# Loads and folded weights of two stages moved into the stage before, mixing unrolled, and all results of the last stage kept on chip

## The diff under test

q and k of attention's first chunk, the mask edge and the identity are loaded during the projection, into buffers that live through both stages; some projection weights share the space of an output buffer for that, and the projection has 3 in place of 4 operand buffers. The folding of the output weight (l2o, kv2l, cproj) is done at the projection's end. The rows y and x of mixing's first chunk are loaded near the end of attention. The dispatch rows are zeroed by nine stores spread over attention. In attention's first steps the shift rows of chunk 0 are written before chunks 2 and 3 are loaded. Mixing runs 16 written-out steps in place of a loop, and its router weight is split after the first chunk's norm. The last stage has 16 result buffers in place of two, and GpSimd computes one of the four row tiles of each chunk.

```diff
+class FirstChunk:
+    def __init__(self, nc, ctx):
+        s = Scope(nc, ctx, "first")
+        self.q = s.sb("q", [98, HG, CH], F32R)
+        self.k = s.sb("k", [98, HG, CH], F32R)
+        self.edge = s.sb("edge", [P, CH])
+        self.loaded = s.sem("loaded")
+def load_qk(sp, d, n, q, k, done):
+    g, c = divmod(n, NC)
+    src = d["qk"].rearrange("s c f (j p) n -> s c f p j n", p=L)
+    for dst, f in ((q[0:L], 0), (q[L:2 * L], 0), (q[2 * L:3 * L], 1), (k[0:L], 2), (k[L:2 * L], 3), (k[2 * L:3 * L], 2)):
+        sp.dma_start(dst.bitcast(F32), src[g, c, f]).then_inc(done, 16)
...
-    OPS = 4
+    OPS = 3
...
+                if c == UNITS - 2 * G:
+                    sp.wait_ge(parts_out[0], 16)
+                    load_qk(sp, d, 0, first.q, first.k, first.loaded)
...
-            for c in range(UNITS - LAG, UNITS):
-                finish(c)
+            pe.wait_ge(mix_fold_in, 6 * 16)
+            pe.wait_ge(roped, 4 * (UNITS - 1))
+            nc.tensor.matmul(lat[0][0][0:64, 0:64], l2o[:], kv2l[:], start=True, stop=True)
+            nc.tensor.matmul(lat[0][0][0:64, 64:65], l2o[:], kv2l_b[:], start=True, stop=True).then_inc(folded, 1)
+            finish(UNITS - 2)
+            pe.wait_ge(roped, 4 * UNITS)
+            pe.wait_ge(weights_done, WV_SPLIT + 2)
...
+            last.then_inc(folded, 1)
+            finish(UNITS - 1)
...
@@ def attend(nc, a, d, kept, first):
+            def empty(i):
+                if i < E:
+                    sp.dma_start(disp_rows[i], empty_rows[:].rearrange("p r c -> p (r c)")).then_inc(disp_zeroed, 16)
+                else:
+                    sp.dma_start(more_rows, empty_rows[:, :, 0:C]).then_inc(disp_zeroed, 16)
+            def first_rows():
+                for i in range(2):
+                    sp.wait_ge(y_out[i], 16 * G * NC // 2)
+                sp.dma_start(kept.yr[:], d["y"][0, 0]).then_inc(kept.rows_in[0], 16)
+                sp.dma_start(kept.xr[:], x_src[0]).then_inc(kept.rows_in[0], 16)
             load(0)
-            sp.dma_start(edge[:], a["edge"]).then_inc(edge_in, 16)
-            sp.dma_start(ident[:], a["ident"]).then_inc(late_in, 16)
+            load(1)
             sp.dma_start(b_v[:], a["b_v"]).then_inc(late_in, 16)
-            for c in range(1, NC):
-                load(c)
-            put_next = store_next = 0
+            sp.dma_start(empty_ids[:], a["empty_ids"]).then_inc(late_in, 16)
+            put_shift(0)
+            load(2)
+            load(3)
+            put_next, store_next = 1, 0
...
+                if h == HG * FIRST_STEP[chunk_of(SLOTS - 2, 0)]:
+                    first_rows()
+                if empty_next < EMPTY and h == HG * FIRST_STEP[chunk_of(2 + empty_next, 0)]:
+                    empty(empty_next)
+                    empty_next += 1
...
@@ def mix_and_route(nc, a, d, kept, early):
-            step((0, 0))
-            with engine.Fori(0, BODIES) as it:
-                for r in range(1, ROUND + 1):
-                    step((it, r))
-            for c in range(BODIES * ROUND + 1, NCH):
+            for c in range(NCH):
                 step((0, c))
...
             deviation((0, 0))
             norm((0, 0), range(TT))
-            run_steps(act, step)
+            ready(act, consts_in, 16 * len(loads))
+            nc.scalar.activation(rw1_high[:], rw1[:], ACT.Copy).then_inc(rw1_split, 1)
+            run_steps(step)
...
@@ def normalize(nc, d, out):
+    MINE = TT - 1
+        result = sb("result", [P, NCH, TT, C])
-        result = sb("result", [P, SUBS, TT, C])
...
+            for ci in range(NCH):
+                pool.wait_ge(norm_ready, ci + 1)
+                nc.gpsimd.tensor_scalar(result[:, ci, MINE], z[:, ci, MINE], rstd[:, ci, MINE:MINE + 1],
+                                        shift[:, ci, MINE:MINE + 1], ALU.mult, ALU.add).then_inc(pool_result, 1)
...
-                if ci >= SUBS:
-                    act.wait_ge(stored[ci % SUBS], 16 * (ci // SUBS))
-                for t in range(TT):
+                for t in range(MINE):
```

More of the change, by code:

```diff
@@ L58, in sem, with open_rows, __init__, project_heads @@
         return self.ctx.enter_context(self.nc.semaphore(f"{self.stage}_{name}"))
-def project_heads(nc, a, d):
+class Carried:
+    def __init__(self, nc, ctx):
+        s = Scope(nc, ctx, "kept", side="right")
+        self.ident = s.sb("ident", [P, P])
+        self.w_out = s.sb("w_out", [P, KC, C])
+        self.b_out = s.sb("b_out", [P, C])
+        self.consts_in = s.sem("consts_in")
+        self.rows_in = [s.sem(f"rows_in{i}") for i in range(2)]
+    def open_rows(self, nc, ctx):
+        s = Scope(nc, ctx, "kept", side="right")
+        self.yr = s.sb("yr", [P, TT, C])
+        self.xr = s.sb("xr", [P, TT, C])
+class FirstChunk:
+    def __init__(self, nc, ctx):
+        s = Scope(nc, ctx, "first")
[8 more added lines that the diff above has]
+        sp.dma_start(dst.bitcast(F32), src[g, c, f]).then_inc(done, 16)
+def project_heads(nc, a, d, kept, first):
     UNITS = B * NC * G
@@ L175, in _ @@
             load(1)
+            nc.gpsimd.memset(first.k[3 * L:3 * L + 2].bitcast(F32), 1.0).then_inc(v_filled, 1)
+            pool.wait_ge(v_filled, 1)
+            nc.gpsimd.memset(ones[:], 1.0).then_inc(v_filled, 1)
+            pool.wait_ge(v_filled, 2)
             nc.gpsimd.memset(v_tok[:, :, :, :, HD + 1:L], 0.0).then_inc(v_filled, 1)
@@ L199, in _ @@
             sp.dma_start(sin[:], a["sin"]).then_inc(tables_in, 16)
-            sp.dma_start(wv[:], a["wv_t"].rearrange("(k p) n -> p k n", p=P)).then_inc(wv_in, 16)
+            sp.dma_start(wv, a["wv_t"].rearrange("(k p) n -> p k n", p=P)).then_inc(wv_in, 16)
+            for dst, src in ((l2o[:], a["l2o"]), (kv2l[:], a["kv2l"]), (kv2l_b[:], a["kv2l_b"]), (l2o_b[:], a["l2o_b"]),
+                             (cproj[:], a["cproj_t"].rearrange("(g r) n -> r g n", r=64)), (cproj_b[:], a["cproj_b"])):
+                sp.dma_start(dst, src).then_inc(mix_fold_in, 16)
+            sp.dma_start(first.edge[:], a["edge"]).then_inc(kept.consts_in, 16)
+            sp.dma_start(kept.ident[:], a["ident"]).then_inc(kept.consts_in, 16)
             def store_v(n):
                 b, chunk = divmod(n, NC)
-                sp.wait_ge(v_filled, 2)
+                sp.wait_ge(v_filled, 4)
                 sp.wait_ge(v_copied, 2 * (n + 1))
@@ L243, in _ @@
             pe.wait_ge(weights_done, SCALED)
-            nc.tensor.matmul(fin_k[:, 0:P], rot[:, 0], wqk_scaled[:], start=True, stop=True).then_inc(folded, 1)
+            nc.tensor.matmul(fin_k[:, 0:P], rot[:, 0], wqk_scaled, start=True, stop=True).then_inc(folded, 1)
             def product(out, terms):
@@ L298, in _ @@
                     values(c // G)
-            for c in range(UNITS - LAG, UNITS):
-                finish(c)
+            pe.wait_ge(mix_fold_in, 6 * 16)
[5 more added lines that the diff above has]
+            pe.wait_ge(weights_done, WV_SPLIT + 2)
+            for g in range(G):
+                half = 64 * (g % 2)
+                nc.tensor.matmul(lat[0][1][half:half + 64, g // 2 * C:(g // 2 + 1) * C], head_map[:], cproj[:, g],
+                                 start=True, stop=True)
+            for g in range(G):
+                last = nc.tensor.matmul(lat[1][0][:, 0:C], bias_col[:], cproj[:, g], start=(g == 0), stop=(g == G - 1))
+            last.then_inc(folded, 1)
+            finish(UNITS - 1)
         @block.scalar
@@ L417, in _ @@
                     dve.wait_ge(wv_in, 16)
-                    nc.vector.tensor_copy(wv_high[:], wv[:]).then_inc(weights_done, 1)
+                    nc.vector.tensor_copy(wv_high[:], wv).then_inc(weights_done, 1)
                     dve.wait_ge(weights_done, WV_HIGH)
-                    nc.vector.tensor_tensor(wv_low[:], wv[:], wv_high[:].bitcast(F32), ALU.subtract).then_inc(weights_done, 1)
+                    nc.vector.tensor_tensor(wv_low[:], wv, wv_high[:].bitcast(F32), ALU.subtract).then_inc(weights_done, 1)
             low_k(UNITS - LAG - 1)
[L422 to L425, removed]
+            dve.wait_ge(folded, WQK_ROTATED + 1)
+            dve.wait_ge(mix_fold_in, 6 * 16)
+            dve.wait_ge(v_filled, 2)
+            nc.vector.tensor_copy(head_map[:], lat[0][0][0:64, 0:64]).then_inc(weights_done, 1)
+            nc.vector.tensor_scalar(bias_col[:], ones[:], lat[0][0][0:64, 64:65], l2o_b[:], ALU.mult, ALU.add).then_inc(weights_done, 1)
+            add_k(UNITS - 2)
+            low_q(UNITS - 2)
+            low_k(UNITS - 2)
+            dve.wait_ge(folded, WQK_ROTATED + 2)
+            nc.vector.tensor_copy(kept.w_out[:].rearrange("p k n -> p (k n)"), lat[0][1][:])
+            nc.vector.tensor_tensor(kept.b_out[:], lat[1][0][:, 0:C], cproj_b[:], ALU.add).then_inc(weights_done, 1)
+            add_k(UNITS - 1)
+            low_q(UNITS - 1)
+            low_k(UNITS - 1)
 KS = [(s, c, kt) for s in range(SLOTS) for c in range(NC) for kt in range(TT * (c + 1))]
@@ L599, with attend @@
 ORDER = Order()
-def attend(nc, a, d):
```

(118 more changed lines are left out.)

263 lines of the change are left out of this document (113 added, 150 removed).

## The computation

```python
qkv = x @ c_attn_w.T + c_attn_b                      # 16 heads of 16
q_lat, k_lat, v_lat = q @ q2l_w.T + q2l_b, k @ kv2l_w.T + kv2l_b, v @ kv2l_w.T + kv2l_b   # 32 latents
q_lat, k_lat = rope(q_lat), rope(k_lat)
att = softmax(causal((q_lat @ wqk_w.T + wqk_b) @ k_lat^T * 32 ** -0.5))
y = (att @ v_lat) @ l2o_w.T + l2o_b
x = layernorm(x + y @ cproj_w.T + cproj_b)
logits = relu(x @ rw1 + rb1) @ rw2 + rb2             # router, hidden 1024, 8 experts
vals, ids = top_k(logits, 2); probs = softmax(vals)
disp[ids, pos] += x rows that fit in an expert's 1024 places
eo = relu(disp @ ew1 + eb1) @ ew2 + eb2
x = layernorm(x + sum over 2 of eo[ids, pos] * probs * keep)
```

## Baseline

| | |
|---|---|
| median of 3 runs | 3036.02 us (3033.51 to 3036.75) |
| the profiled execution's own time | 3034.01 us |
| its span in the profile | 3032.2 us |
| PE (TensorE matmul) busy | 2825.9 us, 93% |
| DVE (VectorE) busy | 2150.7 us, 71% |
| ACT (ScalarE) busy | 1835.4 us, 61% |
| POOL (GpSimd) busy | 794.3 us, 26% |
| moved by DMA | 320.23 MB, mean 106 GB/s |
| stores of zeros into the dispatch rows | 8 of 1036 KB, 15.2 us from issue to landing |

### Its profile

The page is one execution under the profiler, slowest core; times in us unless marked ns, Lnnn a source line. Parts: engine busy times, 40 slices in busy tenths (PEclk is TensorE's granted clock), DMA queues, the critical chain, the costliest instruction groups (busy, mean ns, idle before and its releaser), DMA issues. The chain is left out here.

```text
span 3032.2 us, 49383 instructions
## 1 busy us (share of the span) xinstructions
PE 2825.9 (93%) x16538; PEld 1919.1 (63%) x16538; DVE 2150.7 (71%) x5591; ACT 1835.4 (61%) x3689; POOL 794.3 (26%) x767
## 2 busy tenths in 40 slices
PE   9999779999999999999999999999699995999990
PEld 7888645555555555555555555555377773899980
DVE  7888678888888888888888888886144543545534
ACT  5666425766676676666766667666345443555544
POOL 7888610110110111011011101101134544132220
PEclk9999868999999999999999999999799998999995
DMA  6777752413332432333243143320363221344316
GB/s 222 270 279 277 260 110 53 104 39 70 92 67 54 106 79 51 83 80 80 53 106 75 41 97 79 74 60 9 126 224 106 85 68 45 96 98 89 67 22 229
DMA packets 259660, 320.23 MB, mean 106 GB/s; under 512 B 70578, under 2 KB 157787, under 8 KB 258144
## 3 DMA queue, kind: packets, MB, share of 16 engines
q1 hardware_dynamic: 241760, 294.09, 34.2%
q0 software_dynamic: 17664, 23.19, 3.8%
HBM read 182.76 MB, written 143.95 MB: 108 GB/s over the span
## 5 line engine op out<-in xcount | busy, mean ns | idle before, releaser
L812 ACT ACTIVATE att_probs<-att_score_bank 128x512 f32<-128x512 f32 (+3 forms) x2560 | 1158.6, 551 | 610.2 <-PE att_score_bank L740 603.0
L864 DVE TENSOR_REDUCE att_partial_max<-att_max_bank 128x1 f32<-128x512 f32 x1536 | 1004.4, 687 | 126.7 <-PE att_max_bank L728 121.4
L728 PE MATMUL att_max_bank<-att_k_st,att_q_st 96*128 96x512 f32 (+3 forms) x2560 | 906.4, 389 | 31.3 <-DMA att_v_st<-v_tokens 21.7
L740 PE MATMUL att_score_bank<-att_q_st,att_k_st 98*128 98x512 f32 (+3 forms) x2560 | 924.6, 390 | 10.0 <-DMA att_q_st<-att_max_rows 7.4
L740 PEld LDWEIGHTS att_score_bank<-att_q_st,att_k_st 98*128 98x128 f32 x2560 | 481.1, 190 | 273.6 <-ACT att_probs L812 145.6
L728 PEld LDWEIGHTS att_max_bank<-att_k_st,att_q_st 96*128 96x128 f32 x2560 | 489.5, 193 | 244.0 <-DVE att_partial_max L864 94.3
L868 DVE CUSTOM_DVE_ANT_0 att_edge_sum<-att_max_bank,att_edge 128x128 f32<-128x128 f32 (+3 forms) x1024 | 481.7, 483 | 162.0 <-PE att_max_bank L728 143.3
L754 PE MATMUL att_acc_bank<-att_probs,att_v_st 128*32 128x512 f32 (+3 forms) x5120 | 546.1, 540 | 1.5 <-POOL att_probs L848 0.9
L848 POOL TENSOR_SCALAR_AFFINE_SELECT att_probs<-att_probs 128x512 f32<-128x512 f32 x256 | 162.5, 635 | 1337.8 <-ACT att_probs L812 1337.7
L754 PEld LDWEIGHTS att_acc_bank<-att_probs,att_v_st 128*32 128x32 f32 x5120 | 131.9, 109 | 246.5 <-issue 134.2
L184 POOL TENSOR_TENSOR proj_op_low<-proj_turned,proj_op_high 128x512 fp32r<-128x512 f32 x192 | 244.7, 1296 | 45.4 <-ACT proj_op_high L322 43.1
(11 more groups left out here) (222 smaller groups left out, 3816.1 us busy)
## 6 DMA issues: line engine op xcount, KB each, us to landing
qk_parts<-proj_parts SPq DMA_DIRECT2D x64, 1024.0 KB, 5.1
att_q_st<-qk_parts SPq DMA_DIRECT2D x192, 256.0 KB, 4.0
att_k_st<-qk_parts SPq DMA_DIRECT2D x192, 256.0 KB, 6.1
v_tokens<-proj_v_tok SPq DMA_DIRECT2D x64, 256.0 KB, 4.6
att_v_st<-v_tokens SPq DMA_DIRECT2D x64, 256.0 KB, 7.1
exp_w<-in_ew SPq DMA_DIRECT2D x16, 1024.0 KB, 8.9
dispatched<-mix_empty_rows SPq DMA_DIRECT2D x8, 1036.0 KB, 15.2
exp_rows<-dispatched SPq DMA_DIRECT2D x16, 518.0 KB, 5.4
```

The lines of the kernel that those rows point to most:

```text
L728: nc.tensor.matmul(max_ps[u % MAXB][:, 0:width], q_st[0:3 * L, n % QBUF, j, t * P:(t + 1) * P], k_st[0:3 * L, g % 2, kb, j, 0:width], star ...
L740: nc.tensor.matmul(score_ps[h % SCOREB][:, q0:CH], k_st[:, g % 2, kt // TT, j, (kt % TT) * P:(kt % TT + 1) * P], q_st[:, n % QBUF, j, q0:C ...
L812: nc.scalar.activation(probs[:, k % PROBS, j, q0:CH], score_ps[(HG * k + j) % SCOREB][:, q0:CH], ACT.Exp).then_inc(exped, 1)
L864: nc.vector.tensor_reduce(best, bank[:], AX.X, ALU.max).then_inc(unit_reduced, 1)
```

## Timing with the edit

Faster: a run takes 1.9% less time than it did.

The changed kernel takes 2976.76 us (median of 8 runs, 2975.05 to 2981.6) against 3034.68 us for the kernel before: 0.9811 of it, 95% interval 0.98 to 0.9821, or 57.9 us less. The forecast was 2989 us, 2974 to 3006.

A forecast was written before the change was run, and what follows sets the result against it. TensorE was taken to set the pace inside stages, with the change acting on the seams where it waits and the last stage bound by transfers. 13 + 14 + 2 + 19 - 1 = 47 us saved gave 2989 us, range 2974 to 3006.

The forecast's parts named there:

- Attention's start: Attention's start: first score matmul at about 387 instead of 403.40, 16 us sooner, 13 us after 3 us for folding.
- the folding matmuls: Projection's end: the matmuls folding the output weight now stand there, costing about 3 us.
- Mixing's head: Mixing's start: transposes 19 us sooner with folded weights and first rows there, less 5 us for the split: 14 us.
- the router weight's split: Mixing's start: an ACT and a DVE pass moved from before the transposes to after the first norm, 5 us back.
- unrolling I put at 2 us: Mixing's chunks: written-out steps in place of the loop were to save 2 us.
- The zeroing stores: Attention: nine zeroing stores moved into lightly used queues, charged 1 us.
- the way to a slower kernel: Attention: all nine zeroing stores each delay scores about 11 us, 99 us in all, kernel about 3088; slower 0.03.
- The last stage: Last stage: with sixteen buffers bound by transfers, 20.5 us each way plus 4 at the ends; 19 us sooner.

The follow-up runs named there:

- a second kernel with the loop: Kernel before with sixteen result buffers in the last stage and nothing else changed; ratio 0.9932, 20.6 us less.
- run 50: Not a follow-up run: a count, 50 matmuls TensorE had run from 600 to 611 us in the changed kernel's first trace; that kernel took 2976.76 us.

## Afterwards

### Why the prediction was right, and where its sizes were off

**The main cause.** The change takes 57.9 us (0.9811) out of the seams between stages, where TensorE stood idle for loads, for shift rows, for folded weights and for stores, and out of one loop; TensorE's busy time falls only from 2825.9 to 2818.6 us, its idle time from 206.3 to 157.6. The forecast of 2989 us was 12 us too high, and the 2976.76 measured lies near the low end of its range, 2974. By the two traces the gain is 16.3 us up to mixing's start, 15.4 at mixing's head, 7.4 from there to the last stage, 16.9 in the last stage. No part is over a third of the whole; the largest is the last stage, and sixteen result buffers alone took 20.6 us (15.5 to 25.8) off the kernel before.

**Attention's start.** Forecast was a first score matmul at 387 in place of 403.40 us; it came at 386.82. The mechanism held: with only the shift rows put back behind the loads of chunks 2 and 3 it came at 396.47, and the kernel took 11 us more (0.9848 against 0.9811). So 9.7 us are the order in the queue. The other 6.9 go with q, k and the mask loaded a stage earlier, net of a later start, and were not run by themselves. Two sizes were off, and in the time 387 they cancel by luck. It was worked out from the old start of the stage, 364.60 us, with 3 us for the folding matmuls taken off the gain behind it, so the forecast as a whole stood for about 390. Measured, attention starts 2.1 us later (366.70), and 1.1 of that is there from the projection's first chunk on, so about 1 us is left for the folding, and not 3. From the stage's start to the first score it then takes 20.1 us, where the forecast had 22.4 (and the kernel before 38.8). The part is 16.3 us and not 13.

**Mixing's head.** Forecast 19 us sooner for the transposes and 5 us back for the router weight's split; measured 19.9 and 4.5, together 15.4 against 14. With the first rows loaded in mixing again the kernel took 5.4 us more on the same chip, and the head 7.2 us more; the other 8.2 us of the head go, by subtraction, with the folding and the loads it waited for.

**Mixing's chunks.** The step "unrolling I put at 2 us" was mis-sized, and no row stood behind it. The kernel before with its loop written out and nothing else took 6.1 us less (0.998, 0.997 to 0.9989), so the measured price is at least 3.3 us. The 7.4 us of the two traces are not all the loop's, though. Over the 14 steps from the second chunk to the sixteenth the first trace before has 302.6 us and the first trace after 295.3; a second kernel with the loop has 301.2, and five other traces without it 297.1 to 297.6. In the 302.6 us TensorE is busy 3.2 us longer than in the 301.2, nearly all of it in two steps at a lower granted clock (0.93 in their windows), which the other trace does not have. What the loop adds there is idle time, 1.8 to 3.6 us, mostly a longer wait for ScalarE's activations (15.2 against 12.5 us). The Trainium skill, Runtime: NRT & Kernel Launch, section Instruction fetch mechanics, says that a taken branch can force a fetch of the target page and so a stall. The runs agree with it in that the loop costs time; the extra is spread unevenly, none to 0.8 us a step where the clock is full, and no wait in the traces is marked as such a stall. What in a looped step is slower was not tried and stays open.

**The zeroing stores.** I charged 1 us, and named them as the way to a slower kernel if each of the nine held TensorE up by 11 us. None did: from the first score matmul to mixing's start the kernel took 1763.6 us with them against 1763.3 before. With them back at mixing's start the kernel kept its time (0.9805, 0.9789 to 0.9821, against 0.9811), an interval too wide to tell 1 us from nothing. They land in 4.1 us in attention and in 10.7 at mixing's start.

**The last stage.** Forecast was a stage bound by transfers, 19 us shorter; it is 16.9. The kernel before with sixteen result buffers alone took 20.6 us less (0.9932, 0.9915 to 0.9949), with its last stage at 46.4 us in place of 64.0. The mechanism held: in the changed kernel the last pass is done 10.8 us before the end, and only stores follow. The stage was forecast at 45 us, two times 20.5 at 410 GB/s and 4 at its ends, and takes 47.1. About half of the 2.1 us is the rate: the windows after the loads show 390, then 379 GB/s, which is 1.2 us over 20 us. The rest is the ends: the first 10 us run at 312 GB/s and the last 7.2 at 262, which costs 5.0 us and not 4. The Trainium skill, DMA: Bandwidth & Descriptors, section Bandwidth, gives 425 GB/s for a transfer of 16 MB; this trace, with loads and stores of 512 KB, stays under it, with 411 in its best window of 10 us. GpSimd's share of the rows added nothing: without it the stage took 46.4 us with ScalarE busy until 4 us before the end, with it 46.7 to 47.4 us in five traces, as ScalarE was done sooner and the stores queued instead.

The sum was 47 us and the traces have 56.0: 3.3 from attention's start (0.9 since the stage began 2.1 and not 3 us later, 2.3 since the first score followed sooner), 6.4 from mixing's chunks (7.4 against 2 less 1), 1.4 from mixing's head, and 2.1 less in the last stage. A second trace of the changed kernel is 53.1 us ahead in place of 56.0, so up to 3 us of the miss can be chance.

### What to carry to other kernels

Between stages that end in a barrier, list what the first instruction of the next stage waits for, and load or compute it a stage ahead; a cheaper gain is the order in the queue, where a few small rows that release an engine should go ahead of bulk loads for later chunks. Where a stage streams through two buffers and each pass waits for a store to land, a chunk costs half the sum of pass and landing; with more buffers it costs the larger of the pass and the transfer. Once both are level, giving work to a third engine brings nothing. A time forecast from the old start of a stage does not yet hold what the stage ahead has become longer by, while a time read from a trace does: say which of the two a number is before charging the loss.

### What the runs showed of the hardware

TensorE ran at the lower of its two levels, 1.2 GHz, for short spells in the middle of dense work. Some came in every trace: near 440 to 450 us the first trace of the changed kernel reads

```profile
440.00:450.00 10.00, 9.97 (x22) 6.61 (x23) 9.06 (x20) 3.45 (x7) 0.18 (x1) 0.51 0.60 136
```

and the repeated one has 0.57 there, the kernel before 0.54 from 460 to 470. Others moved from run to run. In the first trace of the changed kernel a window of attention reads:

```profile
600.00:611.00 11.00, 10.89 (x50) 6.73 (x51) 7.30 (x24) 6.09 (x11) 0.74 (x1) 0.69 0.07 14
```

In the repeated one the same stretch reads:

```profile
600.00:611.00 11.00, 10.44 (x58) 6.34 (x59) 9.53 (x36) 6.59 (x14) 0.73 (x1) 1.00 0.08 15
```

TensorE was busy 10.89 and 10.44 of 11 us, but had run 50 matmuls in one and 58 in the other. In the first trace the changed kernel's lead over the kernel before, read at GpSimd's masking steps, fell from 15.5 us (596.84 against 612.38) to 12.8 (640.44 against 653.21); in the repeated one it fell by 0.2. Differences of 2 to 3 us between two single traces of this kernel are therefore not evidence of a change. The zeroing stores in attention are not the cause either: a kernel without them there has a clock of 0.77 in the same window.
